# Routing the tokens of an expert layer in three groups instead of two, with the third routed between expert pairs

## What was changed

The token tiles form three groups of 8, 16 and 8, with slot lists of 48, 80 and 48 tiles: 88 pairs in place of 80. The first group is routed after block 1 of the first stage, the second after block 5, and the third in pieces on VectorE between pairs 6 and 11, with its counts made by TensorE after pair 10. VectorE makes the shared expert's remainder (L1736 before, on GpSimd), and GpSimd's constants are made ahead of the blocks, so that its sends stand right behind them. The shares and the experts of each slot tile are worked out in other pieces between pairs. VectorE combines 18 token tiles between pairs (16 before), at places that a table gives. The zero fill of the slot lists is issued in three parts a turn. The diff, cut:

```diff
-HALVES = 2
-HT = NT // HALVES
-HALF_AT = NB // HALVES
-ST = 80
+GROUPS = (8, 16, 8)
+FIRST = (0, 8, 24)
+SLOT_TILES = (48, 80, 48)
+PAIR0 = (0, 24, 64)
+NP = 88
+GT, ST = 16, 80
 WE = 3 * DM
 REGS = 4
+LAST_PLACES = 10
+COMBINE_AT = tuple(42 + 2 * t for t in range(8)) + tuple(72 + t * 8 // 5 for t in range(10))
...
-FILL = 3 * P
+FILL = (2 * P, 3 * P, 2 * P)
 FILL_TURNS = PAIRS // 2 - 1
-FILL_DONE = FILL_TURNS * HALVES * 16
+FILL_DONE = FILL_TURNS * len(GROUPS) * 16
...
+    counts = [x[:, 0:(n + 1) * NE] for x, n in zip((lg_exp, lg_exp, (gp, up)[(LAST_PLACES + 1) % 2]), GROUPS)]
+    last_counts = m.sb("last_counts", [P, (GROUPS[2] + 1) * NE])
...
+    TAKEN, SLOTS, TILES_DONE, LAST_COUNTS_READ = (1, 3, 7), (2, 4, 9), (5, 6, 10), 8
...
+            i = group_of[p]
+            if p == PAIR0[i]:
+                sp.wait_ge(sent[i], GROUPS[i] * TOPK * 16)
...
-            if b == HALF_AT + 2:
-                pe.wait_ge(S["routed"], SLOTS)
+            if b in (3, 7):
+                pe.wait_ge(S["routed"], SLOTS[(3, 7).index(b)])
...
-            if b == HALF_AT + 1:
-                places(0)
+            if b in (2, 6):
+                places((2, 6).index(b))
...
-        places(1)
...
+            if p == LAST_PLACES + 1:
+                pe.wait_ge(S["routed"], LAST_COUNTS_READ)
...
-        pe.wait_ge(S["routed"], 3 + SLOTS)
+        pe.wait_ge(S["score_ready"], 3)
...
+            if p == LAST_PLACES:
+                places(2)
...
-            if b == HALF_AT:
-                sigmoid(0)
+            if b in (2, 6):
+                sigmoid((2, 6).index(b))
...
-        sigmoid(1)
+        sigmoid(2)
...
-        for b in range(NB):
-            pool.wait_ge(S["s_hi"], b + 1)
-            nc.gpsimd.tensor_tensor(h_lo[b % 2], h[b % 2][:, :], h_hi[b % 2].bitcast(F32), ALU.subtract
-                                    ).then_inc(S["s_lo"], 1)
...
-        def send(i):
-            pool.wait_ge(S["routed"], 3 * i + SLOTS)
-            pool.wait_ge(S["xn_ready"], (i + 1) * HALF_AT)
-            for t in range(HT):
-                b, k0 = i * HALF_AT + t // TPB, t % TPB * DM
+        def send(i, tiles):
+            for t in tiles:
+                b, k0 = (FIRST[i] + t) // TPB, (FIRST[i] + t) % TPB * DM
...
-            pool.wait_ge(sent[1], HT * TOPK * 16)
             for k in range(4):
-                pool.wait_ge(ys_out[k], USED + (i + 1) * HP // 4 * 16)
-            for t in range(HT):
-                ti = i * HT + t
+                pool.wait_ge(ys_out[k], USED + (PAIR0[i] + SLOT_TILES[i] // 2) // 4 * 16)
+            for t in range(GROUPS[i]):
+                ti = FIRST[i] + t
...
+        pool.wait_ge(S["routed"], SLOTS[0])
+        for i in range(len(GROUPS)):
+            pool.wait_ge(S["routed"], SLOTS[i])
+            send(i, range(GROUPS[i]))
+        pool.wait_ge(sent[1], GROUPS[1] * TOPK * 16)
+        for i in range(len(GROUPS)):
             fetch(i)
...
+        def shared_low_hidden(b):
+            dve.wait_ge(S["s_hi"], b + 1)
+            wait(dve, S["s_y"], b - 1)
+            tt(h_lo[b % 2], h[b % 2][:, :], h_hi[b % 2].bitcast(F32), ALU.subtract).then_inc(S["s_lo"], 1)
...
+        def group_sums(i):
+            n, tiles = GROUPS[i], slice(FIRST[i], FIRST[i] + GROUPS[i])
             dve.wait_ge(S["score_ready"], i + 1)
...
+        def group_places(i):
...
+        def best_four(i):
+            n = GROUPS[i]
+            for t in range(n):
+                ch.add(nc.vector.max(top[:, t, :], choice[:, FIRST[i] + t, :]))
             ch.sync()
-            for t in range(HT):
-                ch.add(nc.vector.max_index(index[:, t, :], top[:, t, :], choice[:, i * HT + t, :]))
+            for t in range(n):
+                ch.add(nc.vector.max_index(index[:, t, :], top[:, t, :], choice[:, FIRST[i] + t, :]))
...
+        def ranges(i):
+            n, number = GROUPS[i], counts[i]
             dve.wait_ge(S["counts_ready"], i + 1)
-            ch.link(tt(filled[:, :, :], counts[:, HT * NE:].unsqueeze(2).to_broadcast([P, NE, HT]),
-                       steps[:, :].unsqueeze(1).to_broadcast([P, NE, HT]), ALU.is_gt))
-            ch.link(nc.vector.reduce_sum(used[:, :], filled[:, :, :], AX))
+            if i == 2:
+                number = last_counts[:, :]
+                nc.vector.tensor_copy(number, counts[i]).then_inc(S["routed"], 1)
+                dve.wait_ge(S["routed"], LAST_COUNTS_READ)
...
+        def slots(i):
+            n = GROUPS[i]
+            picked = of_chosen(i, slot[:, 0:n, :])
+            ch.link(nc.vector.reduce_sum(slot_f[:, 0:n * TOPK], picked, AX))
+            nc.vector.tensor_copy(slot_of[i][:, :], slot_f[:, 0:n * TOPK]).then_inc(S["routed"], 1)
...
+        def shares(i):
+            n, part = GROUPS[i], share[i][:, :, :]
+            picked = of_chosen(i, score[:, FIRST[i]:FIRST[i] + n, :])
+            ch.link(nc.vector.reduce_sum(part.rearrange("p t k -> p (t k)"), picked, AX))
...
+        def tile_experts(i, half):
+            n = SLOT_TILES[i]
+            tiles = slice(half * n // 2, (half + 1) * n // 2)
...
+        def route(i):
+            group_sums(i)
+            group_places(i)
+            best_four(i)
+            mark(i)
+            ranges(i)
+            slots(i)
...
+            else:
+                shared_low_hidden(b - 1)
             shared_hidden(b)
-            if b == HALF_AT:
-                choose(0)
-                assign(0)
+            if b == 1:
+                route(0)
+            if b == 5:
+                route(1)
+        shared_low_hidden(NB - 1)
         shared_add(NB - 2)
         shared_add(NB - 1)
-        choose(1)
-        assign(1)
+        tile_experts(0, 0)
+        tile_experts(0, 1)
...
-            if p >= HP + 7 and (p - HP - 7) % 2 == 0 and (p - HP - 7) // 2 < HT:
-                combine((p - HP - 7) // 2)
+            if p in (0, 1):
+                tile_experts(1, p)
+            if p == 2:
+                shares(0)
+            if p == 3:
+                scaled_shares(0)
+            if p == 4:
+                shares(1)
+            if p == 5:
+                scaled_shares(1)
+            if p == 6:
+                group_sums(2)
+            if p == 7:
+                group_places(2)
+            if p == 8:
+                best_four(2)
+            if p == 9:
+                mark(2)
+            if p == LAST_PLACES:
+                ranges(2)
+            if p == LAST_PLACES + 1:
+                slots(2)
+            if p == 13:
+                shares(2)
+            if p == 14:
+                scaled_shares(2)
+            if p in (15, 16):
+                tile_experts(2, p - 15)
+            if p in COMBINE_AT:
+                combine(COMBINE_AT.index(p))
...
-        for ti in range(HT, NT):
+        for ti in range(len(COMBINE_AT), NT):
```

More of the change, by code:

```diff
@@ L469, in fill @@
     def fill(sp, j):
-        for i in range(HALVES):
-            sp.dma_start(a[f"xd{i}"][bass.ds(j * FILL, FILL), :].rearrange("(t p) d -> p t d", p=P),
-                         c["zeros"].unsqueeze(1).to_broadcast([P, FILL // P, DM])).then_inc(c["fill_done"], 16)
+        for i in range(len(GROUPS)):
+            sp.dma_start(a[f"xd{i}"][bass.ds(j * FILL[i], FILL[i]), :].rearrange("(t p) d -> p t d", p=P),
+                         c["zeros"].unsqueeze(1).to_broadcast([P, FILL[i] // P, DM])).then_inc(c["fill_done"], 16)
     def program_sp(sp):
@@ L1386, in moe @@
     score, choice = m.sb("score", [P, NT, NE]), m.sb("choice", [P, NT, NE])
-    gbeats = [m.sb(f"gbeats{i}", [P, HT, NG]) for i in range(3)]
+    gbeats = [m.sb(f"gbeats{i}", [P, GT, NG]) for i in range(3)]
     grank, gwins = m.sb("grank", [P, NT, NG]), m.sb("gwins", [P, NT, NG])
[L1389 to L1392, removed]
@@ L1393, in moe @@
-    picked_of = m.sb("picked_of", [P, HT * TOPK * NE])
-    two = [m.sb(f"two{i}", [P, HT, NE]) for i in range(2)]
-    taken = m.sb("taken", [P, (2 * HT + 1) * NE], F32R)
+    pair = [m.sb(f"pair{i}", [P, GT, NG]) for i in range(8)]
+    top, index = m.sb("top", [P, GT, 8]), m.sb("index", [P, GT, 8], U32)
+    chosen = m.sb("chosen", [P, GT, TOPK])
+    one_hot = [m.sb(f"one_hot{i}", [P, n, TOPK, NE]) for i, n in enumerate(GROUPS[0:2])]
+    one_hot.append(one_hot[0])
+    picked_of = m.sb("picked_of", [P, GT * TOPK * NE])
@@ L1396, in moe @@
+    two = [m.sb(f"two{i}", [P, GT, NE]) for i in range(2)]
+    taken = [m.sb(f"taken{i}", [P, (2 * n + 1) * NE], F32R) for i, n in enumerate(GROUPS[0:2])]
+    taken.append(taken[0])
     below, ones = m.sb("below", [P, P], F32R), m.sb("ones", [P, P], F32R)
-    numbers, steps, up_to = m.sb("numbers", [P, NE]), m.sb("steps", [P, HT]), m.sb("up_to", [P, NE, NE])
+    numbers, steps, up_to = m.sb("numbers", [P, NE]), m.sb("steps", [P, GT]), m.sb("up_to", [P, NE, NE])
     tile_no = m.sb("tile_no", [1, ST])
-    filled, used, ends = m.sb("filled", [P, NE, HT]), m.sb("used", [P, NE]), m.sb("ends", [P, NE])
@@ L1400, in moe @@
[L1400 to L1404, removed]
```

(206 more changed lines are left out.)

18 lines of the change are left out of this document (8 added, 10 removed).

## The program it belongs to

```python
def _L0_ffn_ref(hidden_states, gate_w, e_bias, gate_proj, up_proj, down_proj, shared_gate_w, shared_up_w, shared_down_w):
    ...
    topk_idx, topk_weight = _gate(x, gate_w, e_bias)   # sigmoid scores, best 2 of 4 groups, best 4 of 16 experts, weights scaled to a sum of 2.5
    g = jnp.einsum('th,eih->eti', x, gate_proj)
    u = jnp.einsum('th,eih->eti', x, up_proj)
    inter = jax.nn.silu(g) * u
    expert_out = jnp.einsum('eti,ehi->eth', inter, down_proj)
    sel = expert_out[topk_idx, jnp.arange(T)[:, None]]
    y = jnp.einsum('tkh,tk->th', sel, topk_weight)
    ...
    return y + shared_out            # shared_out: one more gated expert, for every token
```

## Where the time went without the edit

| what | value |
|---|---|
| time, median of 3 runs | 1478.14 us (1473.82 to 1478.88) |
| profiled execution | 1475.6 us, span of its trace 1473.9 us |
| TensorE busy over the span | 1250.4 us (85%) |
| VectorE busy | 953.9 us (65%) |
| ScalarE busy | 778.9 us (53%) |
| GpSimd busy | 828.3 us (56%) |
| GpSimd indirect sends (L1770) | 128, of them 96 from the later blocks' rows |
| GpSimd indirect fetches (L1783) | 128, 121.1 us busy in all, mean 946 ns |

### Its profile

One profiled execution on the slowest core, in us unless ns is written; L12 is line 12 of the kernel. 1 busy time (PEld: TensorE's weight loads), 2 busy tenths in 40 slices (PEclk: granted clock), 3 DMA queues, 4 the chain that ended last, 5 costly groups with the idle time before them and its releaser, 6 DMA issues.

```text
span 1473.9 us, 42119 instructions
## 1 busy us (share of the span) xinstructions
PE 1250.4 (85%) x13906; PEld 1079.8 (73%) x13906; DVE 953.9 (65%) x3580; ACT 778.9 (53%) x2020; POOL 828.3 (56%) x887
## 2 busy tenths in 40 slices
PE   5899999999999999999999999985106999999500
PEld 4688888888888888888877777874105888888400
DVE  7477777777777777777779979756601333466433
ACT  3676776767777677676766761361002444444100
POOL 3287767766776676776642134521777730654276
PEclk9999999999999999999999999997657999999855
DMA  5432322223223232222200000120226865777543
GB/s 184 122 107 75 96 89 89 80 89 102 68 90 102 72 97 89 89 80 89 91 4 1 1 12 2 74 99 0 100 103 203 267 212 158 235 243 237 163 133 117
DMA packets 117896, 157.17 MB, mean 107 GB/s; under 512 B 13184, under 2 KB 92288, under 8 KB 117312
## 3 DMA queue, kind: packets, MB, share of 16 engines
q1 hardware_dynamic: 103728, 121.21, 26.5%
q0 software_dynamic: 12288, 33.57, 7.0%
q10 hardware_dynamic: 1808, 1.45, 0.3%
HBM read 87.76 MB, written 68.42 MB: 106 GB/s over the span
## 4 chain that ended last, share of the span: by engine, by line
PE 70%; POOL 9%; DVE 7%; issue 6%; ACT 2%; DMA 2%; POOLq 0%; DVEq 0%; SPq 0%; ACTq 0%
PE at_pj L92 9%; PE at_pj L93 8%; PE at_pj L94 8%; PE at_sc L540 7%; PE at_sc L528 5%; PE ex_up L1602 5%; PE ex_gp L1602 5%; PE ex_yp L1618 4%; POOL xd L1770 4%; PE at_ob L566 4%; POOL ex_xn_rest L1783 3%; PE ex_tp L1592 2%; PE ex_yp L1611 1%; DVE rec_conv L1302 1%; PE rec_px L1084 1%
## 5 line engine op out<-in xcount | busy, mean ns | idle before, releaser
L640 ACT ACTIVATE at_prob<-at_prob,at_least 128x257 f32<-128x257 f32 x512 | 257.0, 503 | 140.2 <-DVE at_least L772 140.2
L695 POOL TENSOR_TENSOR at_prob<-at_prob,at_inv 128x514 f32<-128x514 f32 x256 | 264.6, 1044 | 81.7 <-DVE at_inv L780 72.3
L689 POOL TENSOR_TENSOR c_ctx_lo<-c_ctx_raw,c_ctx_hi 128x1028 fp32r<-128x1028 f32 x63 | 151.0, 2397 | 124.3 <-ACT c_ctx_hi L632 124.3
L1783 POOL DMA_INDIRECT ex_xn_rest<-yd,ex_slot_of x128 | 121.1, 946 | 151.6 <-DMA yd<-k_conv 96.7
L772 DVE CUSTOM_DVE_ANT_0 at_prob<-at_sc,c_mask_add 128x257 f32<-128x257 f32 x512 | 198.6, 422 | 0.0
L92 PE MATMUL at_pj<-c_wh,c_ctx_hi 128*128 128x256 f32 x512 | 163.0, 318 | 0.0
L92 PE MATMUL at_pj<-c_ctx_hi,c_wh 128*128 128x258 f32 (+1 forms) x512 | 145.8, 285 | 3.5 <-PEq L119 3.5
L93 PE MATMUL at_pj<-c_ctx_hi,c_wl 128*128 128x258 f32 (+1 forms) x512 | 145.8, 285 | 0.0
L94 PE MATMUL at_pj<-c_ctx_lo,c_wh 128*128 128x258 f32 (+1 forms) x512 | 145.5, 284 | 0.0
L93 PE MATMUL at_pj<-c_wh,c_ctx_lo 128*128 128x256 f32 x512 | 144.0, 281 | 0.0
L94 PE MATMUL at_pj<-c_wl,c_ctx_hi 128*128 128x256 f32 x512 | 143.6, 280 | 0.0
(11 more groups left out here) (319 smaller groups left out, 3249.3 us busy)
## 6 DMA issues: line engine op xcount, KB each, us to landing
c_ctx_raw<-in_ctxT SPq DMA_DIRECT2D x64, 514.0 KB, 4.0
xd<-k_gate SPq DMA_DIRECT2D x62, 384.0 KB, 3.2
k_gate<-xd SPq DMA_DIRECT2D x80, 256.0 KB, 3.6
yd<-k_conv SPq DMA_DIRECT2D x80, 256.0 KB, 2.4
ex_weights<-in_w_exp SPq DMA_DIRECT2D x4, 1536.0 KB, 12.1
g_x_tok<-in_x SPq DMA_DIRECT2D x8, 512.0 KB, 10.8
out<-g_x_tok SPq DMA_DIRECT2D x8, 512.0 KB, 3.2
vw<-f_vw_sb SPq DMA_DIRECT2D x32, 64.0 KB, 1.7
```

The source lines that it names most:

```text
L640: nc.scalar.activation(prob[:, b, g, :], prob[:, b, g, :], ACT.Exp, bias=least[b][:, g:g + 1], scale=-1.0, accum_out=total[b][:, g:g + 1]) ...
L689: nc.gpsimd.tensor_tensor(ctx_lo[par][:, :, :], ctx_raw[par][:, :, :], ctx_hi[par][:, :, :].bitcast(F32), ALU.subtract).then_inc(S["ctx_lo ...
L695: nc.gpsimd.tensor_tensor(prob[:, b, 2 * h:2 * h + 2, :], prob[:, b, 2 * h:2 * h + 2, :], inv[b][:, 2 * h:2 * h + 2].unsqueeze(2).to_broad ...
L1783: pool.indirect_dma_start(out=back[ti % 4][:, k * DM:(k + 1) * DM], out_offset=None, in_=a[f"yd{i}"], in_offset=bass.IndirectOffsetOnAxis( ...
```

## A guess before measuring

TensorE was taken not to be the bound before the change, standing still while GpSimd sent the first half's rows. The terms 72 - 26 - 4 + 30 gave 72 us gained and a forecast of 1406 us, range 1392 to 1426.

## Measured

Change in run time: -4.7%.

| | before | after |
|---|---|---|
| median | 1477.76 us (1473.82 to 1478.88, 4 runs) | 1407.51 us (1406.26 to 1408.11, 4 runs) |
| span of the profiled execution | 1473.9 us | 1405.5 us |
| TensorE busy | 1250.4 us (85%) | 1277.1 us (91%) |

The ratio is 0.9528, with a 95% interval of 0.9509 to 0.9547. The kernel became 70 us faster, and the measured time lies inside the forecast range (1406 us, 1392 to 1426).

What follows compares the result with a forecast made beforehand.

Steps and rivals of the forecast that it cites:

- The gain at the start: Start of the pairs: first group's 32 sends run under the shared expert, pairs start at about 1047 instead of 1119, 72 us gained.
- two routings of about 10 and 16 us for one of about 24: First stage: with two routings replacing one, it was still to end near 1040.
- Eight more pairs at 3.25 us: Pairs: 88 at 3.25 us take 286 us, 26 more than 80.
- 4 us for VectorE's routing pieces and the third group's counts: Pairs: 4 us added for VectorE pieces longer than a pair's slack and for the third counts.
- a load wait of 6 us: Pairs: the 6 us load wait seen once before the change was kept.
- 72 - 26 - 4 + 30: Whole kernel: start gain, minus extra pairs, minus VectorE pieces and counts, plus tail gain; 72 us gained.
- The tail: After the last store: 64 fetches, 90 us, become 40 of 1.26 us, 50 us, with some 9 us around them.
- The way to the slower side: Pairs: collisions and VectorE's pieces make 88 pairs take 4.25 us each, about 1488 us; slower by over 0.5% had chance 0.02.

## Review

### Why the prediction was right

The forecast was 1406 us (1392 to 1426) and the kernel took 1407.5. The main cause of the gain, as measured: the pairs of expert tiles start 65 us earlier, with the first gated product at 1054.8 instead of 1119.6 us, because GpSimd's sends of the first tokens no longer stand in front of them. The old kernel's TensorE waited 66.1 us in one piece for the first load; in the changed kernel that wait is gone:

```profile
PE ex_tp L1592 <- DMA k_gate<-xd: 66.1, 1, 66.1
```

```profile
PE ex_yp L96 <- DVE k_wil L1840: 15.8, 3, 8.3
PE ex_yp L1553 <- DVE ex_taken L1903: 11.3, 2, 7.6
PE ex_tp L1602 <- DVE ex_tile_w L1958: 2.9, 1, 2.9
...
PE ex_tp L1602 <- DMA k_gate<-xd: 0.3, 1, 0.3
```

These are TensorE's waits between 960 and 1400 us (total, times, longest), before and after. What is left is VectorE's work in the first stage: its marks for the counts (the waits on L1903), its table of experts (L1958), and its remainders (L1840), the longest wait of which (8.3 us) is for one that stands behind the second routing in VectorE's program.

**Two parts made the early start, and they need each other.** The change both halves the first group's sends (32 instead of 64) and takes the remainders off GpSimd, so that the sends can run while the shared expert is still computed. Three groups with all else of the change, but with the remainders left on GpSimd, put the first product at 1089.1 us, 30.5 us earlier than before. The free GpSimd alone, with two halves, put it at 1099.4, 20.2 us earlier. Together they gave 64.8, which is 14 more than the sum. With GpSimd held until the last block, the first group's sends began at 1042 us although it had been routed after block 1; with the 64 sends of a half begun at 1010 us, TensorE still waited 40.7 us. In whole times these kernels took 1448.6 and 1454.4 us, against 1407.5 with both parts and 1477.8 with neither.

**The gain at the start was forecast too large, 72 us for 65.** The prediction let the first stage end near 1040 as before, taking two routings of about 10 and 16 us for one of about 24. The product of the shared expert's hidden rows marks each block (durations, then first and last start; before and after):

```profile
L1830 DVE TENSOR_TENSOR ex_h<-ex_act_g,ex_up x8: 666/677/686, 955.3 to 1028.9; 128x512 f32<-128x512 f32 x8
```

```profile
L1835 DVE TENSOR_TENSOR ex_h<-ex_act_g,ex_up x8: 677/679/687, 957.0 to 1043.6; 128x512 f32<-128x512 f32 x8
```

From the first to the last it took 73.6 us before and 86.6 after, 13 us longer. With three groups but the remainders on GpSimd it took 81.5, and with two halves and the remainders on VectorE 77.5. So two routings in place of one cost 8 to 9 us and the remainders on VectorE 4 to 5, and both add up to the 13. The prediction had counted about 2 for the routing and nothing for the remainders. VectorE's timeline (start, length) gives the routings themselves, by their first and last operations: the old one, with its shares and its table of experts, then the two of the changed kernel, which has moved those pieces out of the stage:

```profile
984.26 0.42 DVE L1845 TENSOR_TENSOR ex_choice<-ex_score,ex_e_bias 128x256 f32<-128x256 f32 x1
...
1013.65 0.19 DVE L1924 CAST ex_tile_w<-ex_tile_e 1x80 int32<-1x80 f32 x1
```

```profile
967.47 0.29 DVE L1854 TENSOR_TENSOR ex_choice<-ex_score,ex_e_bias 128x128 f32<-128x128 f32 x1 [2.29 <-ACT ex_score L1678]
...
981.31 0.18 DVE L1933 CAST ex_slot_of<-ex_slot_f 128x32 uint32<-128x32 f32 x1
...
1012.26 0.42 DVE L1854 TENSOR_TENSOR ex_choice<-ex_score,ex_e_bias 128x256 f32<-128x256 f32 x1 [2.40 <-ACT ex_score L1678]
...
1033.23 0.20 DVE L1933 CAST ex_slot_of<-ex_slot_f 128x64 uint32<-128x64 f32 x1
```

They took 14 and 21 us, not 10 and 16, and the old one 30, not 24: 5 to 6 us more for VectorE instead of 2. The waits for the scores ahead of the new ones, 2.3 and 2.4 us, are new as well; no run separates these parts further. The stage's last VectorE work ended at 1050 us instead of the 1040 supposed. TensorE stands still beside a routing:

```profile
1024.00 0.57 PE L1553 MATMUL ex_yp<-ex_taken,ex_below 128*128 128x272 f32 x1 [7.58 <-DVE ex_taken L1903]
...
1036.52 0.55 PE L96 MATMUL ex_yp<-k_wih 128*128 128x256 f32 x1 [8.32 <-DVE k_wil L1840]
```

After the wait of 7.58 us its clock is down: from 1020 to 1040 us the granted clock was 0.50, the lower level of 1.2 GHz, and the sixteen counting products of the second group took 3.64 us; from 1040 to 1050 it was back at 1.00. By the Trainium skill, page TensorE: Matmul & The Clock Gate, section Part 1, an idle TensorE falls to half its clock and has only these two levels; the rows agree.

**The pairs cost what was forecast, and the two additions to them came to almost nothing.** Eight more pairs at 3.25 us are 26.0 us, and the stretch grew by 26.7. The prediction added 4 us for VectorE's routing pieces and the third group's counts. In the trace the counts took 0.90 us of TensorE, and the pieces took nothing: from 1080 to 1100 us, with VectorE busy for 16 of 20 us, TensorE was busy for 20.00. This term was too large by about 3 us, which made up for part of the late start. The prediction also kept a load wait of 6 us within the pairs, read from a load of 5.94 us in the chain of waits before. TensorE has no such wait in either trace. These are the windows around that load, before (at 1344.73 us) and after (at 1299.87 us): us, busy and count of TensorE, its weight load, VectorE, ScalarE, GpSimd, then TensorE's clock, DMA share, GB/s:

```profile
1320.00:1360.00 40.00, 39.90 (x221) 34.60 (x220) 24.05 (x49) 16.45 (x37) 20.95 (x23) 1.00 0.78 241
```

```profile
1260.00:1320.00 60.00, 59.68 (x333) 51.93 (x331) 29.20 (x57) 25.21 (x56) 33.55 (x35) 1.00 0.76 230
```

TensorE worked on earlier pairs while the load ran, and lost 0.1 and 0.3 us; its list of waits above has 0.3 us for loads. The misreading did no harm, since the same 6 us stood on both sides and are no term of 72 - 26 - 4 + 30.

**The tail was forecast at 30 us less and gave 30.3.** Before, 16 tiles were fetched after the last store, none ahead of it. After, 10 remain, since 18 are combined between pairs and four more are fetched ahead; 6 tiles at 5.0 us are 30. With only 14 combined early, the tail grew by 19.7 us for four tiles. With 20 fetches left out it shrank by 23.0; there VectorE's adding and the fetches' time to landing had become the bound. The Trainium skill, page DMA: Bandwidth & Descriptors, section Issuing engine by pattern, gives indirect DMAs to GpSimd; here all 256, sends and fetches, were issued there, and these kernels changed only when they run and how many come last.

**That the forecast was only 1.5 us off is partly luck.** The gain at the start was put 7.2 us too high and the pairs' extra cost 3.3 us too high, so half of the first error was hidden. Between the two traces the gain is 68.4 us. Between the medians it is 70.3, because the execution profiled before was 2 us faster than its median; that hid 2 us more.

**The way to the slower side did not happen.** It had loads, sends and fetches collide until a pair took 4.25 us. TensorE was busy for 60.00 of 60 us from 1140 to 1200 at a DMA share of 0.72, and the mean over 88 pairs is 3.3 us.

Not tried: what the third group is worth alone. The eight more pairs cost 26 us, and the small last group is what leaves only 8 tiles to wait for the last store; no run had two unequal groups. Nor was the move of the shares and tables to places between pairs tried by itself; it is part of every run with three groups.

### What to carry to other kernels

Where an engine issues many small transfers that others wait for, look in its program for what stands ahead of them: here in the kernel with three groups, eight short subtractions on GpSimd held the first sends back from 982 to 1042 us, and three groups with these subtractions left in place gave 30.5 of the 64.8 us at the start. Cut the first batch so that its transfers fit under the stage before, and price the cut in the stage that it interrupts, since a second routing there cost 8 to 9 us. A tail of fetches is counted in fetches: 1.25 us each here, so combining one tile more between the pairs was worth 5 us from 14 to 18 tiles. Beyond 18 nothing was tried. A load that stands in a chain of waits with 6 us is not yet 6 us lost: look whether the engine behind it was busy meanwhile.

### What the runs showed of the hardware that had not been expected

The pace of indirect sends hardly depended on what ran beside them: a median of 0.96 us each both while TensorE stood still and beside TensorE at full pace with a DMA share of 0.86. The 96 later sends started 1.26 us apart on average before and 1.28 after, where the longest occupied GpSimd for 1.43 us. In both main traces one load of a pair takes about 6 us (5.94 before, 6.14 after) in the last third of the pairs, against a median of 4.3 us for the loads around it after the change. TensorE loses at most 0.3 us there; no run tells why the load is long.
